# Moving the bringing in of x and of the context from a phase of its own into the first slots of the main stream

## The diff under test

The phase `load_phase` is dropped and its work becomes part of `main_phase`. The slots now begin at -28. Group i is turned in slot -28 + 7 * i // 5: slots -28, -27, -26, -24, -23, -21, -20, -19, -17, -16, -14, -13, -12, -10, -9 and -7. In such a slot the turning, the copies and the next fetch stand ahead of the slot's other work on PE, DVE, ACT and SP. The transfers of groups 0 and 1 stand at the head of SP's list in the setup. The 16 copies into `rolled` leave the setup for SP's slots -23, -21, -19 and -17, and the first mask matmuls wait for them. The job `c` of groups 0 to 15 now waits until its group's x is in `xt`.

```diff
 # setup_phase, SP
+            for i in range(2):
+                sp.dma_start(c.in_x[:, i], ins["x"][G * i:G * i + G].rearrange("b s d -> s b d")).then_inc(c.came[i], 16)
+                sp.dma_start(c.in_c[0:SC, i], ins["ctx_1024"][G * i:G * i + G].rearrange("b s d -> s b d")).then_inc(c.came[i], 16)
             load(c.cond[:], ins["cond_1024"])
...
-            sp.wait_ge(masks, 2)
-            for b in range(4):
-                mask = c.mask_nat if b < 2 else c.mask_t
-                for q in range(4):
-                    r = 32 * ((q + b) % 4)
-                    sp.dma_start(c.rolled[r:r + 32, b, :], mask[32 * q:32 * q + 32, :]).then_inc(rolled, 16)
-            sp.wait_ge(rolled, 16 * 16)
 # load_phase is removed whole
 # main_phase
-    slots = range(plan.first, plan.last)
+    load_slot = {-28 + 7 * i // 5: i for i in range(NG)}
+    slots = range(min(load_slot), plan.last)
 # PE
+            def bring_in(i):
+                pe.wait_ge(c.came[i % 2], 32 * (i // 2 + 1))
+                if i >= 2:
+                    pe.wait_ge(kept_x, i - 1)
+                    pe.wait_ge(kept_c, i - 1)
+                for b in range(G):
+                    m = t.transpose(c.ps_st[i % 2][:, S * b:S * b + S], c.in_x[:, i % 2, b, :], c.eye[:])
+                m.then_inc(turned_x, 1)
+                for b in range(G):
+                    m = t.transpose(c.ps_nat[i % 2][:, SC * b:SC * b + SC], c.in_c[0:SC, i % 2, b, :], c.eye[0:SC, 0:SC])
+                m.then_inc(turned_c, 1)
             def centre(job):
+                if which == "n" and i < NG:
+                    pe.wait_ge(kept_x, i + 1)
             def masks(nat, st):
                 if nat is not None and nat > 0:
                     pe.wait_ge(maxed, nat)
+                elif nat is not None:
+                    pe.wait_ge(rolled, 16 * 16)
+                    pe.wait_ge(kept_c, NG)
                 if st is not None and st > 0:
                     pe.wait_ge(exped, st)
+                elif st is not None:
+                    pe.wait_ge(kept_x, NG)
             for slot in slots:
+                if slot in load_slot:
+                    bring_in(load_slot[slot])
 # DVE, first in its slot
+            def keep_x(i):
+                dve.wait_ge(turned_x, i + 1)
+                v.tensor_copy(c.xt[:, NT * i:NT * i + NT], c.ps_st[i % 2]).then_inc(kept_x, 1)
 # ACT, first in its slot
+            def keep_ctx(i):
+                act.wait_ge(turned_c, i + 1)
+                a.activation(c.ct[:, NC * i:NC * i + NC], c.ps_nat[i % 2][:, 0:NC], ACT.Copy).then_inc(kept_c, 1)
 # SP
+            def fetch(i):
+                sp.wait_ge(turned_c, i - 1)
+                sp.dma_start(c.in_x[:, i % 2], ...).then_inc(c.came[i % 2], 16)
+                sp.dma_start(c.in_c[0:SC, i % 2], ...).then_inc(c.came[i % 2], 16)
+            def roll_mask(b):
+                mask = c.mask_nat if b < 2 else c.mask_t
+                for q in range(4):
+                    r = 32 * ((q + b) % 4)
+                    sp.dma_start(c.rolled[r:r + 32, b, :], mask[32 * q:32 * q + 32, :]).then_inc(rolled, 16)
             for slot in slots:
+                if slot in load_slot and load_slot[slot] + 2 < NG:
+                    fetch(load_slot[slot] + 2)
+                if slot in (-23, -21, -19, -17):
+                    roll_mask((slot + 23) // 2)
```

More of the change, by code:

```diff
@@ L50, in setup_phase @@
                                                  s("su_silu_d"), s("su_copied"))
-    made, masks, mask_ps, rolled = s("su_made"), s("su_masks"), s("su_mask_ps"), s("su_rolled")
+    made, masks, mask_ps = s("su_made"), s("su_masks"), s("su_mask_ps")
     steps, cleared = s("su_steps"), s("su_cleared")
@@ L194, in _ @@
             t.matmul(c.ps_pj[0][:, 0:D], c.bp[:, 0:1].broadcast_to([128, 128]), c.eye[:], start=True, stop=True).then_inc(made, 1)
[L197 to L245, removed]
 ATTENTIONS = 3
@@ L366, in by_act, with main_phase @@
         return job[0] in ("v", "c", "m")
-def main_phase(nc, c, out, ctx):
+def main_phase(nc, c, x_in, ctx_in, out, ctx):
     s = lambda x: ctx.enter_context(nc.semaphore("m_" + x))
@@ L385, in main_phase @@
     stored = [s("stored0"), s("stored1")]
+    turned_x, turned_c, kept_x, kept_c, rolled = s("turned_x"), s("turned_c"), s("kept_x"), s("kept_c"), s("rolled")
     plan = Plan()
-    slots = range(plan.first, plan.last)
+    load_slot = {-28 + 7 * i // 5: i for i in range(NG)}
+    slots = range(min(load_slot), plan.last)
     half = lambda h: slice(64 * h, 64 * h + 64)
@@ L721, in gate_mlp @@
                 m.then_inc(gated, 1)
+            def keep_x(i):
+                dve.wait_ge(turned_x, i + 1)
+                v.tensor_copy(c.xt[:, NT * i:NT * i + NT], c.ps_st[i % 2]).then_inc(kept_x, 1)
             for slot in slots:
+                if slot in load_slot:
+                    keep_x(load_slot[slot])
                 in_self = slot < NG * PER + PER
@@ L842, in _ @@
             a.preload_act_table_set("natural_log_exp_and_others")
+            def keep_ctx(i):
+                act.wait_ge(turned_c, i + 1)
+                a.activation(c.ct[:, NC * i:NC * i + NC], c.ps_nat[i % 2][:, 0:NC], ACT.Copy).then_inc(kept_c, 1)
             for slot in slots:
+                if slot in load_slot:
+                    keep_ctx(load_slot[slot])
                 if unit_at(slot) is not None:
@@ L985, in _ @@
                     at_slot.setdefault(slot_of(PER * i) - LEAD + r, []).extend((i, x, t) for t in ts)
+            def fetch(i):
+                sp.wait_ge(turned_c, i - 1)
+                sp.dma_start(c.in_x[:, i % 2], x_in[G * i:G * i + G].rearrange("b s d -> s b d")).then_inc(c.came[i % 2], 16)
+                sp.dma_start(c.in_c[0:SC, i % 2], ctx_in[G * i:G * i + G].rearrange("b s d -> s b d")).then_inc(c.came[i % 2], 16)
+            def roll_mask(b):
[3 more added lines that the diff above has]
+                    sp.dma_start(c.rolled[r:r + 32, b, :], mask[32 * q:32 * q + 32, :]).then_inc(rolled, 16)
             for slot in slots:
+                if slot in load_slot and load_slot[slot] + 2 < NG:
+                    fetch(load_slot[slot] + 2)
+                if slot in (-23, -21, -19, -17):
+                    roll_mask((slot + 23) // 2)
                 if even(unit_at(slot + 3)):
@@ L1075, in two_layers @@
         c.turned_mask = c.ps_po[0][:].bitcast(BF16)
+        c.came = [ctx.enter_context(nc.semaphore("came%d" % b)) for b in range(2)]
         setup_phase(nc, c, ins, ctx)
-        load_phase(nc, c, ins["x"], ins["ctx_1024"], ctx)
-        main_phase(nc, c, out, ctx)
+        main_phase(nc, c, ins["x"], ins["ctx_1024"], out, ctx)
 def rope_tables():
```

## The program it belongs to

```python
# layer 0
mod = cond @ adaLN_W + adaLN_b                      # nine parts of 128
x = x + g_msa * (attention(rope(q), rope(k), v of ln(x) * (1+sc) + sh, mask_SxS) @ attn_out_W)
x = x + g_x   * (attention(q of ln(x)..., k and v of ctx, mask_BxS2) @ co_W)
x = x + g_mlp * (gelu(xm @ mlp_W1 + b1) @ mlp_W2 + b2)
# layer 1
xq  = ada_ln(x, cond);  xkv = ada_ln(ctx, cond)
x = x + (attention(xq @ Wq + bq, xkv @ Wkv + bkv) @ Wp + bp)
```

## Where the time went without the edit

| | us |
|---|---|
| median of 3 runs | 1338.84 |
| lowest and highest run | 1338.6, 1342.22 |
| the profiled execution | 1344.21 |
| its span, first to last instruction | 1342.4 |
| PE busy | 1196.5 (89%) |
| POOL busy | 900.0 (67%) |
| ACT busy | 888.5 (66%) |
| DVE busy | 736.5 (55%) |

### One profiled run, no edit

One profiled execution on the slowest core, in us unless ns is written; L12 is line 12 of the kernel. 1 busy time (PEld: TensorE's weight loads), 2 busy tenths in 40 slices (PEclk: granted clock), 3 DMA queues, 4 the chain that ended last, 5 costly groups with the idle time before them and its releaser, 6 DMA issues.

```text
span 1342.4 us, 42596 instructions
## 1 busy us (share of the span) xinstructions
PE 1196.5 (89%) x16674; PEld 664.3 (49%) x16674; DVE 736.5 (55%) x1613; ACT 888.5 (66%) x1527; POOL 900.0 (67%) x1798
## 2 busy tenths in 40 slices
PE   2455898899989888999999999899998999999998
PEld 2432454444444444555555555444443566666676
DVE  6213666667667665666666666222224566666553
ACT  0112565665666656778777777777876778888765
POOL 0018777777786866778778773466877778888742
PEclk9997999999999999999999999899999799999878
DMA  2425555455455444464565453000033456666651
GB/s 73 128 74 98 95 89 95 79 94 95 75 98 94 71 82 78 65 103 81 82 103 85 79 101 56 1 1 0 1 50 51 78 99 114 121 114 116 106 97 29
DMA packets 147257, 105.84 MB, mean 79 GB/s; under 512 B 25050, under 2 KB 146803, under 8 KB 147059
## 3 DMA queue, kind: packets, MB, share of 16 engines
q1 hardware_dynamic: 147058, 103.12, 43.1%
HBM read 9.08 MB, written 4.19 MB: 10 GB/s over the span
## 4 chain that ended last, share of the span: by engine, by line
PE 60%; POOL 15%; ACT 9%; issue 7%; SPq 1%; DVE 1%; DMA 0%; POOLq 0%; ACTq 0%
PE ps_po L580 10%; PE ps_st L559 6%; PE ps_nat L525 6%; PE ps_pj L477 5%; PE ps_pj L434 4%; PE ps_pj L460 4%; ACT p L824 4%; PE ps_pj L455 4%; PE ps_st L592 4%; PE ps_po L601 3%; PE ps_nat L533 3%; POOL ht L926 3%; PE ps_pj L468 2%; POOL ht L921 2%; PE ps_pj L440 2%
## 5 line engine op out<-in xcount | busy, mean ns | idle before, releaser
L660 DVE TENSOR_REDUCE negmax<-ps_nat 128x8 f32<-128x616 f32 (+1 forms) x384 | 360.9, 940 | 198.5 <-PE ps_nat L525 112.7
L824 ACT ACTIVATE p<-ps_st 128x1024 f32<-128x1024 f32 (+1 forms) x256 | 260.9, 1019 | 208.5 <-PE ps_st L559 206.5
L580 PE MATMUL ps_po<-p,vz 77*32 77x128 f32 (+1 forms) x6144 | 258.7, 288 | 2.6 <-ACT p L824 2.1
L882 POOL TENSOR_TENSOR ot<-vv,den 128x256 f32<-128x256 f32 x192 | 139.9, 729 | 150.3 <-ACT den L812 144.7
L824 ACT ACTIVATE p<-ps_st,key_bias 77x1024 f32<-77x1024 f32 x128 | 141.9, 1109 | 64.7 <-PE ps_st L559 64.7
L580 PEld LDWEIGHTS ps_po<-p,vz 77*32 77x32 f32 (+1 forms) x6144 | 150.5, 112 | 42.0 <-issue 6.4
L559 PE MATMUL ps_st<-stacks 64*77 64x128 bf16 (+1 forms) x3072 | 160.3, 226 | 7.3 <-ACT p L824 6.4
L525 PE MATMUL ps_nat<-stacks 64*128 64x77 bf16 (+1 forms) x3072 | 135.7, 211 | 3.6 <-DMA stacks<-parts 2.7
L525 PEld LDWEIGHTS ps_nat<-stacks 64*128 64x128 bf16 x3072 | 78.8, 97 | 116.3 <-issue 101.5
L894 POOL TENSOR_TENSOR whole<-whole,parts 128x512 f32<-128x512 f32 x96 | 98.9, 1030 | 51.3 <-ACT parts L759 51.1
L559 PEld LDWEIGHTS ps_st<-stacks 64*77 64x77 bf16 (+1 forms) x3072 | 106.6, 111 | 48.3 <-issue 26.5
(11 more groups left out here) (138 smaller groups left out, 2158.0 us busy)
## 6 DMA issues: line engine op xcount, KB each, us to landing
stacks<-parts SPq DMA_DIRECT2D x512, 128.0 KB, 3.1
stacks<-parts SPq DMA_DIRECT2D x256, 77.0 KB, 2.7
p<-in_x_dram SPq DMA_DIRECT2D x16, 256.0 KB
out_dram<-part SPq DMA_DIRECT2D x16, 256.0 KB, 2.3
stacks<-mt SPq DMA_DIRECT2D x192, 12.0 KB
p<-in_ctx_dram SPq DMA_DIRECT2D x16, 154.0 KB
stacks<-in_L_xcond_adaLN_W_dram SPq DMA_DIRECT2D x1, 576.0 KB
w<-in_L_xcond_mlp_W_dram SPq DMA_DIRECT2D x2, 256.0 KB
```

Of the source, the lines that this page charges most:

```text
L580: m = t.matmul(c.ps_po[step % 2][32 * g:32 * g + 32, S * p:S * p + S], c.vz[0:nk, i % 2, step % G, g, at:at + 32], c.p[0:nk, hh, S * g:S * ...
L660: v.tensor_reduce(c.negmax[:, step % 2, :].rearrange("p (h q g) -> p h q g", h=2, q=2)[:, :, p, :], c.nat_pair[:].rearrange("p (h n) -> p ...
L824: a.activation(c.p[0:nk, 2 * p:2 * p + 2, :].rearrange("p h n -> p (h n)"), c.st_pair[0:nk, :], ACT.Exp, bias=bias).then_inc(exped, 1)
L882: p.tensor_tensor(c.ot[:, i % 2, :, S * j:S * j + S], c.vv[:, step % 2, :].rearrange("q (p n) -> q p n", p=2), c.den[:, step % 2, :].rearr ...
```

## Measured

The edit saved 2.7% of the run time.

The changed kernel takes 1301.28 us (median of 4 runs, 1296.66 to 1309.05) against 1338.72 for the kernel before: a ratio of 0.9725, 95% interval 0.9666 to 0.9785. The profiled execution took 1309.05 us, its span is 1307.3: 35.1 us less than the span of before.

The account below looks back on a forecast made before the run. Two thin stages in sequence, a latency ring of loads and a dependent chain, bound the start. First scores 28.6 us earlier, POOL's norm 31.7, taken as 30 off the median 1338.84, give 1309 us; range 1298 to 1318.

Parts of the forecast that it names:

- The stage that goes: Load stage of 48.6 us, a latency ring, laid over the thin 34.3 us chain stage; first scores come earlier, gain 30 us.
- The setup: Four transfers at SP's head cost 1.8 us; rolled copies leave, so PE's next phase can begin at 36.1.
- The walk: Slot-by-slot times from setup to first scores: centring of group 0 at 42.9, first scores 90.5 to 91.5, 28.6 us earlier.
- Reads behind copies: DVE's copies of groups 7 and 8 precede its q and k reads, holding banks: q read 59.6, `kr` starts 65.1.
- The landing behind stacks: Group 15's fetch among SP's stacks: 4.4 us from issue to PE, or about 1 us later.
- the rule on ring order: Skill rule: DMA engines consume one sequencer's queue in order; stacks land up to 1.45 us later, gain 27.
- check in the prediction: Second sum, to POOL's norm of group 2: from 123.92 to 92.2, 31.7 us earlier.
- (a): Rival: PE keeps its upper clock, four chain matmuls take 1.1 us, not 2.04; 3.7 us more, 1305; 10%.
- (b): Rival: fetches hide wholly, scores at 81 to 85, gain 35 to 39, about 1302; 18%.
- (c): Rival: contention, each landing takes 5.0 us, not 3.6, eight exposed; 11 us lost, gain 19, 1320; 12%.
- (d): Rival: SP's in-order list serialises the ring, 6.7 us per fetch; scores at 132.4, slower, 1351; 3%.
- (e): Rival: nothing overlaps, the chain waits for the load; only first landing and rolled tail less 1.8 go, 1333; 2%.

Follow-up runs that it names:

- turned first: Changed kernel with all sixteen groups turned in slots of their own ahead of the chain (-42 to -27): 1331.6 us, ratio 0.9948 to the kernel before.
- copies-last kernel: Changed kernel with DVE's copy of x and ACT's copy of the context last in their slot, not first: 1301.2 us, ratio 0.9718 to before.
- six buffers: Changed kernel with six buffers for fetched groups, not two, the first six fetched at the setup's tail: 1294.6 us, ratio 0.9696 to before.

## Afterwards

### Why the prediction was right, and where its sizes were off

- **The stage that goes.** Right in kind. Two thin stages laid over each other make the gain: turned first, the kernel keeps only 8 of some 37 us.
- **The setup.** Forecast 1.8 us for four transfers, found 36.22 - 34.02 = 2.2, as SP's list ended 2.07 us later (22.24 against 20.17). PE began at 36.52 (36.1).
- **The walk.** Centring 43.3 (42.9), `m` 46.5 (46.4), norm of group 0 50.6 (52.0), `q` 53.8 (55.7), q split 69.9 (71.8), k split 76.7 (78.8), `q` of group 1 73.7 (75.6), group 15 at 85.7 (88.1 to 89), first scores 87.6 (90.5 to 91.5). The step that was mis-sized is PE's work, priced throughout at the slower rate. In nine of the twelve groups from 4 on the four transposes of x take 0.60 to 0.66 us and not 1.1, so that group 4 is reported 0.9 us after its start and not 1.7, and group 4 starts 1.4 us after `m` and not 2.1: together this brings the norm 1.4 us forward. `q` comes 1.9 us earlier, as it waits for the norm only and no longer for group 6. The q and k splits and `q` of group 1 keep those 2 us; faster stacks (0.73 us each at 69.89 and not 0.92) and the shorter turning of group 15 make 2.9 of them at the first scores.
- **Reads behind copies.** Right: `q` was read at 57.86 behind the copy of 57.25, and PE waited for DVE at `kr` (63.90, forecast 65.1). It was worth 1 to 2 us, since landings take its place.
- **The landing behind stacks.** Group 15 took 4.7 us from issue to PE, between my 4.4 and 5.4. The stretch was as full as forecast (DMA share 0.92 at 72 to 80). By the rule on ring order this would have cost 3 us more; no such delay is seen here, but the rule wasn't tested alone.
- **The marker.** I summed to the first scores. What sets the stream is POOL's norm of group 2: it gained 34.5 us when the scores gained 32.5, and the copies-last kernel moved it by 2 us while the scores stood still. Over all kernels its gain agrees with the gain in time at equal clock to 2.5 us, but for six buffers (42.2 and 45.9). Its check in the prediction (31.7) was the better of the two sums, and I should have taken it rather than the middle.
- **The rivals.** (a), the clock, came in part: nine of the 16 turnings ran at the fast rate, but 0.50 was still granted at 56 to 60 and 72 to 76, and of the four matmul pairs that (a) names `c` and `q` of group 1 kept their 2.00 us while `m` took 1.58 and `q` 1.63: 0.9 us of the 3.7. (b) needed the landings gone, and they weren't; the first scores, 87.6, came halfway between its 81 to 85 and my 91. With six buffers its sum came true: 40.9 us from the centring to the scores, against its 38 to 42. (c), (d) and (e) are out: nine waits for landings, 2.7 us at most, and (85.70 - 38.2) / 14 = 3.4 us per group.
- **The rest.** Of a gain of 37 to 41 us by the medians, 34.5 are there at the norm of group 2, where 30 were forecast, and 36.5 is the estimate at equal clock. The remainder goes with the clock: the mean over the executions of the changed kernel was 0.0043 higher, 3.3 us by the fit. From slot 0 on the profiled executions take 1193 to 1205 us, the longest with the lowest mean clocks. The prediction had no term for the clock of the later stream; at equal clock its miss is 5 us and not 8 (1303.5 against 1309).

### What to carry to other kernels

Two stages that are each bound by latency, one with an idle compute side and one with an idle DMA side, are worth laying over each other even where engines run in order; find the wait that lasts by walking the slots, and count the chain's own later step (here POOL's norm), not the first visible one. Transfers that are needed late belong at the tail of an issue-bound list, not at its head. Compare times together with the mean granted clock of each execution: here a difference of 5 us between two medians was mostly that. A low DMA share in a stage of few buffers says nothing of how far the DMA engines could go: give it more buffers once, and read the full rate.

### What the runs showed of the hardware

In all 16 groups of the load phase four transposes take 1.1 us, also with six buffers, where they follow each other with waits of 0.3 us (its busy time is shown above). In the changed kernel the same four take 0.60 us at 47.91, after two pairs of matmuls of 512 columns (43.33 and 46.50), and 1.12 again at 56.10, where 0.50 was granted. But the granted clock is given as 1.00 both for the load phase with its 1.1 us and for the stretch of the 0.60 us, so durations, not that column, showed PE's rate there. "TensorE: Matmul & The Clock Gate" of the Trainium skill ("What's actually happening") says that the clock gate is set by how busy PE has been; in these runs turning alone did not bring the shorter durations, and why isn't shown.
